# Sorting stage of a four-layer graph network: two matmuls a look-up in place of three, a 16-bit compare, two scatter items moved

## The chip, the cores and the metric

The kernel runs on one core of a Trainium2 chip, as one launch. The metric is the device time of one execution in microseconds (us), the median of three runs. Beside it stands one execution that the hardware profiler recorded; all rows of the trace are from that one. TensorE has two clock levels, 1.2 and 2.4 GHz; the profile shows the level as the granted clock, 0.50 and 1.00.

## The reference

Node features `x` (3125 x 256) pass through four layers, each a graph step and a feed-forward step, with a layer norm ahead of each. All graph steps use the same 53125 edges, given as `src` and `dst`.

```python
edge_index = jnp.stack([src, dst])
x = x + _L0_gnn_ref(_layernorm(x, axis=-1), edge_index, ...)
x = x + _L0_ffn_ref(_layernorm(x, axis=-1)[None], ...)[0]
x = x + _L1_gnn_ref(_layernorm(x, axis=-1), edge_index, edge_attr_256, ...)
...
x = x + _L2_gnn_ref(_layernorm(x, axis=-1), edge_attr_20, ..., edge_index)
...
x = x + _L3_gnn_ref(_layernorm(x, axis=-1), edge_index, ...)
```

The graph steps gather rows of the nodes at one end of each edge and sum over the edges that share the other end (`segment_sum`). Nothing in the reference sorts the edges: the kernel does so once, ahead of the first layer, so that later stages find edges with the same node beside each other.

## The kernel before

Each stage is a block with its own list of instructions for each engine. A block ends on every engine with a DRAIN and a barrier, and `Stage` adds another barrier; a stage's time is that of its longest engine.

**The sorting stage** (`place_stage`, L1690 on) finds for every edge its place in the order by `dst` (pass s = 0) and in the order by `src` (s = 1). The edges lie as 416 tiles of 128, in G = 52 groups of 8 tiles. A node number is split into a low part (7 bits) and a high part (W = 25 values).

First, `count_group` (L1791, L1795) makes for each group a table of counts, `counts[s][:, g, n, :]`: for the low part in a partition and the high part in a column, how many edges of the group's first n + 1 tiles have it. ScalarE copies it from PSUM as 16-bit floats (`keep`, L1878, L1879). The tables of pass 1 are counted between the groups of pass 0, four groups behind. `find_begins` then works out, for each group, how many edges with the same or a smaller number come before it, and keeps that offset as two 16-bit tables: `begin_hi` (rounded) and `begin_lo` (the rest).

Then each pass runs over its groups, TensorE one group ahead of the look-ups:

- `spread_lo` (L1807): two matmuls of 512 columns that make from the low bits of 4 tiles the ground for a one-hot; ScalarE's `turn` (L1886) turns it into `lot`, the one-hot of the low part.
- `look` (L1818): for each of the 8 tiles `lot` selects rows of the tables by matmuls of 25 columns that add up in PSUM: the counts of the tiles ahead in the group (none for the first tile), `begin_hi` and `begin_lo`. That makes 23 matmuls a group and 2392 over both passes.
- `compare` (L1830) and the two `mark` (VectorE L1987, ScalarE L1893) find which edges of a tile have the same number; `rank` (L1840 to L1843) counts those ahead of an edge.
- `take` on VectorE: the product of the looked-up 8 x 25 columns with `hit`, the one-hot of the high part (L1994), its reduction (L1995), and the sum with the rank, which is the edge's place (L1996). `hit` itself is made by a compare (L2013) that reads 32-bit operands and writes 16 bit.

VectorE's list for a group is `make_hot` for pass 1 (L1958, L1960, in pass 0 only), `mark` of the group, `take` of the group before, the compare into `hit`. TensorE's is spread, look of the group before, spread, look, rank of the group before, compare, and in pass 0 a `count_group` of pass 1. SEL, the PSUM tile of the look-ups, has two buffers, as have `lot`, `hit` and `after`.

**The scatters.** GpSimd meanwhile sends rows of the 256 edge features to their places: an item is 8 indirect DMAs (L1596) and a copy of the keys (L1580), one item for a group of pass 0. There are 52 items for `dst`. `dst_rows.share(n)` hands the next n of them to a stage: 25 to the sorting stage, 5 to the first graph layer (`l0_gnn_stage`, block end L506), which also scatters 8 items of the short rows for `src`, 1 to a norm stage, 21 to the first feed-forward stage, the rest to the stage after. SP's queue loads the rows of an item four items ahead (L1567).

Of the kernel before, what the change touches and what calls it, by code (L numbers as in the profile page):

```python
# [9 lines left out]
BF16 = mybir.dt.bfloat16  # L10
# [3 lines left out]
ALU = mybir.AluOpType  # L14
AX = mybir.AxisListType.X

P = 128
# [13 lines left out]
ETILES = CHUNKS * CT  # L31
# [1659 lines left out]
def place_stage(core, x, consts, keys, base, count, place, keys_f, ends, share, packing, first_rows):  # L1691
# [4 lines left out]
    G, W = ETILES // 8, TILES  # L1696
    HB = 8 * W
# [3 lines left out]
    with Stage(core, "place") as st:  # L1701
        nc, ps = core.nc, core.ps
        raw = ends[:].rearrange("p s n -> p (s n)").bitcast(I32).rearrange("p (s n) -> p s n", s=2)
        split_lo, split_hi = st.sb("split_lo", [P, 2, ETILES], BF16), st.sb("split_hi", [P, 2, ETILES])
        every_lo = st.sb("every_lo", [P, P, 8], BF16)
        lo_hot = st.sb("lo_hot", [P, 2, P, 8], BF16)
        hi_hot = st.sb("hi_hot", [P, 2, 8, W], BF16)
        hit = st.sb("hit", [P, 2, 8, W], BF16)
# [22 lines left out]
        names = ("spread", "turned", "looked", "ranked", "taken", "placed", "padded", "x_loaded", "packed")  # L1731
        spread, turned, looked, ranked, taken, placed, padded, x_loaded, packed = map(st.sem, names)
# [11 lines left out]
        with st.block() as block:  # L1744
# [35 lines left out]
            def _(pe):  # L1780
# [28 lines left out]
                def look(s, g, k):  # L1809
                    h = s * G + g  # L1810
                    if k == 0 and h >= 2:
                        pe.wait_ge(taken, h - 1)
                    pe.wait_ge(turned, h * 2 + k + 1)
                    for j in range(4):
                        t = k * 4 + j
                        what = ([counts[s][:, g, t - 1, :]] if t else []) + [begin_hi[:, g], begin_lo[:, g]]
# [97 lines left out]
            def _(dve):  # L1914
# [9 lines left out]
                ch.add(nc.vector.tensor_copy(every_lo[:], core.c("iota").unsqueeze(2).broadcast_to([P, P, 8])))  # L1924
                ch.add(nc.vector.tensor_copy(ident[:], core.c("ident")))
# [55 lines left out]

                def mark(s, g):
# [6 lines left out]
                def take(s, g):  # L1989
# [4 lines left out]
                    ch.link(nc.vector.tensor_tensor(picked, ps[:, SEL[h % 2], 0:HB].rearrange("p (t a) -> p t a", a=W), hit[:, h % 2], ALU.mult))  # L1994
# [7 lines left out]
                for s in range(2):  # L2002
                    find_begins(s)
                    for g in range(G + (BEHIND if s == 0 else 1)):
# [6 lines left out]
                        if g < G:  # L2011
                            h = s * G + g
                            ch.add(nc.vector.tensor_tensor(hit[:, h % 2], core.c("iota25").unsqueeze(1).broadcast_to([P, 8, W]),  # L2013
                                                           split_hi[:, s, g * 8:g * 8 + 8].unsqueeze(2).broadcast_to([P, 8, W]), ALU.is_equal))
# [1704 lines left out]
def gnn_ffn_kernel(nc, a, out):  # L3719
# [3 lines left out]
    with ExitStack() as ctx:  # L3723
# [23 lines left out]
        with ExitStack() as until_sums:  # L3747
            windows = Windows(core, until_sums)
            with ExitStack() as rows_on_chip:
                dst_rows.open(core, rows_on_chip, "dst_row")  # L3750
                place_stage(core, a["x"], a["consts"], (a["dst"], a["src"]), base, count, place, keys_f, ends, dst_rows.share(25), packing, first_rows)
# [115 lines left out]
```

## Time and profile before

| | us |
|---|---|
| median of three runs | 4507.1 (4505.8 to 4510.8) |
| the profiled execution as timed | 4520.5 |
| its span, first to last instruction | 4518.6 |
| mean granted clock of TensorE | 0.861 |
| sorting stage in it, by its block end | 0 to 422.9 |
| first graph layer | 422.9 to 583.8 |

In the views, PE is TensorE, PEld its weight loads, DVE VectorE, ACT ScalarE, POOL GpSimd, SP SyncE; a q behind a name is the engine's sequencer or DMA queue. In a timeline row stand the start, the duration, engine, line and operation, output and inputs, and in brackets the idle time ahead of it with what ended it. Busy times overlap between engines.

### The profile page before, as it was taken

The page shows a single profiled execution, that of the slowest core. Times are in us where ns is not written, and L with a number is a line of the kernel's source. Part 1 is how long each engine was busy: PE and PEld are TensorE (multiplying, and loading weights), DVE is VectorE, ACT ScalarE, POOL GpSimd, SP SyncE. Part 2 cuts the span into 40 slices and gives each one's busy share as a digit, 9 for nine tenths or more (in the row PEclk, how much of TensorE's full clock was granted, in tenths as well). Part 3 has the DMA queues.
Part 4 walks back from the last instruction along what each step waited for, and adds up shares of the span by engine and source line. Part 5 has one row for each costly group of instructions (what it writes and reads, how often), then busy time and mean ns, then how long its engine had stood idle before and what let it go on. Part 6 is the DMA issues. An engine that isn't in the chain of part 4 may idle for free. (4 is left out here: it accounts for less than half of the span.)

```text
span 4518.6 us, 75485 instructions
## 1 busy us (share of the span) xinstructions
PE 3633.8 (80%) x20890; PEld 2915.3 (65%) x20890; DVE 2836.9 (63%) x6154; ACT 1719.1 (38%) x3863; POOL 2510.1 (56%) x2542
## 2 busy tenths in 40 slices
PE   5997579879999999527399999479999677877288
PEld 4765457667878878425288888367777466666165
DVE  8877566458898898741488888343333345554753
ACT  3765422203333333212266666233333223333132
POOL 6885767667777777464577776200000277776300
PEclk8755779989999999758699999779999778888589
DMA  9565256279999999535488887220000167776400
GB/s 210 187 214 178 82 157 200 71 251 323 336 335 335 332 335 335 176 91 157 123 237 244 239 242 222 88 66 0 0 0 0 59 183 212 208 212 202 113 15 28
DMA packets 661732, 790.42 MB, mean 175 GB/s; under 512 B 151811, under 2 KB 584051, under 8 KB 657812
## 3 DMA queue, kind: packets, MB, share of 16 engines
q1 hardware_dynamic: 369553, 300.43, 22.6%
q0 software_dynamic: 117920, 308.04, 22.5%
q10 hardware_dynamic: 174083, 179.76, 12.9%
q8 instruction: 91, 1.49, 0.1%
q14 instruction: 85, 0.70, 0.0%
HBM read 516.89 MB, written 275.42 MB: 175 GB/s over the span
## 5 line engine op out<-in xcount | busy, mean ns | idle before, releaser
L2831 POOL DMA_INDIRECT fl_far<-x_table,fl_index x416 | 459.6, 1105 | 150.8 <-issue 126.5
L1596 POOL DMA_INDIRECT by_dst<-dst_row,place x416 | 434.9, 1045 | 182.8 <-issue 103.7
L2219 POOL DMA_INDIRECT a_far<-kv_table,a_index x416 | 440.3, 1058 | 140.8 <-issue 124.5
L2554 POOL DMA_INDIRECT a_far<-src_table,a_index x416 | 416.5, 1001 | 131.7 <-issue 123.1
L2868 PE MATMUL ps<-fl_w,fl_hid 128*128 128x256 f32 x1664 | 399.6, 383 | 25.7 <-ACT ps L2940 24.9
L3664 POOL DMA_INDIRECT starts<-p_out,p_at x25 | 24.7, 986 | 705.1 <-DMA starts<-p_zero 697.4
L2253 PE MATMUL ps<-a_w,a_edge_t 128*128 128x256 f32 x1664 | 397.2, 382 | 0.0
L2868 PEld LDWEIGHTS ps<-fl_w,fl_hid 128*128 128x128 f32 x1664 | 310.3, 191 | 70.7 <-issue 31.2
L2253 PEld LDWEIGHTS ps<-a_w,a_edge_t 128*128 128x128 f32 x1664 | 302.7, 192 | 33.1
L1223 ACT ACTIVATE f_hid<-ps,f_bn 128x320 f32<-128x320 f32 x320 | 197.6, 617 | 327.3 <-PE ps L1177 327.3
L1264 DVE SCALAR_TENSOR_TENSOR x_sb<-ps,f_cw,x_sb 128x256 f32 x200 | 96.8, 484 | 342.7 <-PE ps L1188 342.7
L2403 DVE TENSOR_TENSOR a_far<-ps,a_far 128x1024 f32<-128x1024 f32 x208 | 253.9, 1221 | 70.9 <-PE ps L2253 59.2
L2368 ACT COPY a_out<-ps 128x528 f32<-128x528 f32 x208 | 124.8, 601 | 414.6 <-PE ps L2305 414.5
L2608 PE MATMUL ps<-a_msg,a_same 128*128 128x264 f32 x832 | 265.0, 466 | 15.1 <-ACT a_msg L2627 11.4
L1625 POOL DMA_INDIRECT by_src<-a_src_row,a_src_row_place_now x208 | 211.9, 1019 | 79.5 <-issue 40.6
L2264 PE MATMUL ps<-xn_sb,a_spread 128*128 128x256 f32 x832 | 222.5, 390 | 30.5 <-issue 29.4
L2656 ACT COPY a_out<-ps 128x528 f32<-128x528 f32 x208 | 124.7, 601 | 271.6 <-PE ps L2608 271.5
L2305 PE MATMUL ps<-a_msg,a_same 128*128 128x264 f32 x832 | 222.0, 391 | 3.2 <-ACT a_out L2368 1.5
L2608 PEld LDWEIGHTS ps<-a_msg,a_same 128*128 128x128 f32 x832 | 178.2, 228 | 50.5 <-issue 20.2
L2264 PEld LDWEIGHTS ps<-xn_sb,a_spread 128*128 128x128 f32 x832 | 150.2, 190 | 74.4 <-issue 52.6
L1188 PE MATMUL ps<-f_w,f_hid 128*128 128x256 f32 x800 | 179.7, 380 | 3.9 <-ACT f_hid L1223 3.9
L3046 DVE TENSOR_TENSOR fl_msg<-ps,fl_far 128x512 f32<-128x512 f32 x208 | 142.4, 685 | 63.9 <-DMA fl_far<-x_table,fl_index 44.4
(583 smaller groups left out, 9314.3 us busy)
## 6 DMA issues: line engine op xcount, KB each, us to landing
partial<-a_out ACTq DMA_DIRECT2D x208, 546.0 KB
a_edge<-by_dst SPq DMA_DIRECT2D x104, 516.0 KB
partial_f<-fl_out ACTq DMA_DIRECT2D x26, 2056.0 KB
dst_row<-in_edge_attr SPq DMA_DIRECT2D x52, 1024.0 KB
xn_sb<-q_table SPq DMA_DIRECT2D x416, 128.0 KB
fl_keys<-key_rows SPq DMA_DIRECT2D x26, 1024.0 KB
a_keys<-local_rows SPq DMA_DIRECT2D x104, 128.0 KB
m_far<-kv_table SPq DMA_DIRECT2D x15, 640.0 KB, 7.2
```

Of the source, the lines that this page charges most:

```text
L1223: nc.scalar.activation(hid[:, e % 2, layer, m, half * HALF:(half + 1) * HALF], ps[:, n % 4, 0:HALF], ACT.Relu, bias=bn[:, layer, 2, e * KD ...
L1596: self.nc.gpsimd.indirect_dma_start(out=self.table, out_offset=bass.IndirectOffsetOnAxis(ap=self.place[:, n:n + 1], axis=0), in_=self.row[ ...
L1625: self.nc.gpsimd.indirect_dma_start(out=self.table, out_offset=bass.IndirectOffsetOnAxis(ap=self.place_now[:, k, t:t + 1], axis=0), in_=se ...
L2219: gathered[b % 4].count(nc.gpsimd.indirect_dma_start(out=far[:, b, u, :], out_offset=None, in_=kv_table, in_offset=bass.IndirectOffsetOnAx ...
L2253: last = nc.tensor.matmul(ps[:, PROJ[v], t * D:(t + 1) * D], edge_t[:, v, t, k, :], w_sb[:, k, :], start=(k == 0), stop=(k == KD - 1))
L2264: last = nc.tensor.matmul(ps[:, NEAR[v], t * D:(t + 1) * D], spread[:, b % 2, v * 2 + t, :], near[:, b % 4, v * 2 + t, :], start=True, sto ...
L2305: last = nc.tensor.matmul(ps[:, first_sum_bank(scores, v) + t, 0:SEG], same[:, s, v * 2 + t, :], msg[:, s % 2, v * 2 + t, :], start=True, ...
L2403: nc.vector.tensor_tensor(kv, e, kv, ALU.add).then_inc(added, 1)
L2554: gathered[b].count(nc.gpsimd.indirect_dma_start(out=far[:, b, u, :], out_offset=None, in_=src_table, in_offset=bass.IndirectOffsetOnAxis( ...
L2608: last = nc.tensor.matmul(ps[:, SUMS[v] + t, 0:SEG], same[:, s, v * 2 + t, :], msg[:, s % 2, v * 2 + t, :], start=True, stop=True)
L2831: gathered[q * 4 + t // 4].count(nc.gpsimd.indirect_dma_start(out=far[:, q, t, :], out_offset=None, in_=table, in_offset=bass.IndirectOffs ...
L2868: last = nc.tensor.matmul(ps[:, FILT[v], u % 2 * D:(u % 2 + 1) * D], hid[:, qb % 2, k, u * P:(u + 1) * P], w2_sb[:, k, :], start=False, st ...
```

## The change

The low part of a group's offset, `begin_lo`, is added once for each group to the seven count tables that look-ups read, by a new instruction `join` on VectorE; a look-up then needs two tables in place of three (the first tile of a group, which has no count table, reads `begin_lo` itself). TensorE waits for `join` ahead of a group's look-ups. The compare into `hit` reads 16-bit operands, `split_hi` (now 16 bit) and a new constant `every_hi`, in the layout [25, 8]; the product reads `hit` transposed for that. Two of the 52 `dst` items move from the first graph layer to the sorting stage.

```diff
-        split_lo, split_hi = st.sb("split_lo", [P, 2, ETILES], BF16), st.sb("split_hi", [P, 2, ETILES])
-        every_lo = st.sb("every_lo", [P, P, 8], BF16)
+        split_lo, split_hi = st.sb("split_lo", [P, 2, ETILES], BF16), st.sb("split_hi", [P, 2, ETILES], BF16)
+        every_lo, every_hi = st.sb("every_lo", [P, P, 8], BF16), st.sb("every_hi", [P, W, 8], BF16)
...
-        hit = st.sb("hit", [P, 2, 8, W], BF16)
+        hit = st.sb("hit", [P, 2, W, 8], BF16)
...
+                    if k == 0:
+                        pe.wait_ge(joined, h + 1)
                     pe.wait_ge(turned, h * 2 + k + 1)
...
-                        what = ([counts[s][:, g, t - 1, :]] if t else []) + [begin_hi[:, g], begin_lo[:, g]]
+                        what = [counts[s][:, g, t - 1, :] if t else begin_lo[:, g], begin_hi[:, g]]
...
+                ch.add(nc.vector.tensor_copy(every_hi[:], core.c("iota25").unsqueeze(2).broadcast_to([P, W, 8])))
...
+                def join(s, g):
+
+                    nc.vector.tensor_tensor(counts[s][:, g, 0:7, :], counts[s][:, g, 0:7, :], begin_lo[:, g].unsqueeze(1).broadcast_to([P, 7, W]), ALU.add).then_inc(joined, 1)
...
-                    ch.link(nc.vector.tensor_tensor(picked, ps[:, SEL[h % 2], 0:HB].rearrange("p (t a) -> p t a", a=W), hit[:, h % 2], ALU.mult))
+                    ch.link(nc.vector.tensor_tensor(picked, ps[:, SEL[h % 2], 0:HB].rearrange("p (t a) -> p t a", a=W), hit[:, h % 2].rearrange("p a t -> p t a"), ALU.mult))
...
                     find_begins(s)
+                    join(s, 0)
...
-                            ch.add(nc.vector.tensor_tensor(hit[:, h % 2], core.c("iota25").unsqueeze(1).broadcast_to([P, 8, W]),
-                                                           split_hi[:, s, g * 8:g * 8 + 8].unsqueeze(2).broadcast_to([P, 8, W]), ALU.is_equal))
+                            ch.add(nc.vector.tensor_tensor(hit[:, h % 2], every_hi[:], split_hi[:, s, g * 8:g * 8 + 8].unsqueeze(1).broadcast_to([P, W, 8]), ALU.is_equal))
+                        if g + 1 < G:
+                            join(s, g + 1)
...
-                place_stage(core, a["x"], a["consts"], (a["dst"], a["src"]), base, count, place, keys_f, ends, dst_rows.share(25), packing, first_rows)
+                place_stage(core, a["x"], a["consts"], (a["dst"], a["src"]), base, count, place, keys_f, ends, dst_rows.share(27), packing, first_rows)
...
-                        l0_gnn_stage(core, xt, early, first_rows, dst_rows.share(5), src_first.share(99), base, count, ends, windows, local_rows)
+                        l0_gnn_stage(core, xt, early, first_rows, dst_rows.share(3), src_first.share(99), base, count, ends, windows, local_rows)
```

## Rows read from the trace of the kernel before

**Rows 1.** Windows: stretch, busy us of PE PEld DVE ACT POOL, clock, DMA, GB/s

```profile
160.50:222.00 61.50, 51.80 (x982) 42.28 (x982) 54.75 (x152) 44.79 (x85) 49.56 (x49) 0.91 0.61 190
...
290.20:416.50 126.30, 126.30 (x2101) 86.76 (x2102) 95.10 (x247) 94.49 (x149) 73.20 (x81) 0.50 0.51 162
```

**Rows 2.** Instructions of the block-end lines: duration ns min/median/max, first and last start us

```profile
L1744 POOLq DRAIN  x1: 15282/15282/15282, 377.0 to 377.0; - x1
...
L1744 DVEq DRAIN  x1: 17/17/17, 422.7 to 422.7; - x1
...
L506 DVEq DRAIN  x1: 10/10/10, 570.5 to 570.5; - x1
...
L506 POOLq DRAIN  x1: 8540/8540/8540, 575.1 to 575.1; - x1
```

**Rows 3.** Timeline of VectorE, one group of the second pass

```profile
340.74 0.75 DVE L1987 TENSOR_SCALAR place_after<-ps,const_sb 128x512 bf16<-128x512 f32 x1 [0.28 <-PE ps L1830]
341.40 0.36 DVE L1994 TENSOR_TENSOR xn_sb<-ps,place_hit 128x200 f32<-128x200 f32 x1
341.79 0.36 DVE L1995 TENSOR_REDUCE xn_sb<-xn_sb 128x8 f32<-128x200 f32 x1
342.19 0.17 DVE L1996 TENSOR_TENSOR place<-ps,xn_sb 128x8 int32<-128x8 f32 x1
342.62 0.37 DVE L2013 TENSOR_TENSOR place_hit<-const_sb,place_split_hi 128x200 bf16<-128x200 f32 x1 [0.26 <-DVE place L1996]
343.26 0.75 DVE L1987 TENSOR_SCALAR place_after<-ps,const_sb 128x512 bf16<-128x512 f32 x1 [0.28 <-PE ps L1830]
```

**Rows 4.** Timeline of VectorE, one group of the first pass, clock 1.00

```profile
185.65 0.74 DVE L1987 TENSOR_SCALAR place_after<-ps,const_sb 128x512 bf16<-128x512 f32 x1
...
187.53 0.37 DVE L2013 TENSOR_TENSOR place_hit<-const_sb,place_split_hi 128x200 bf16<-128x200 f32 x1 [0.26 <-DVE place L1996]
187.81 0.68 DVE L1958 TENSOR_TENSOR place_lo_hot<-place_every_lo,place_split_lo 128x1024 bf16<-128x1024 bf16 x1
188.41 0.36 DVE L1960 TENSOR_TENSOR place_hi_hot<-const_sb,place_split_hi 128x200 bf16<-128x200 f32 x1
188.69 0.74 DVE L1987 TENSOR_SCALAR place_after<-ps,const_sb 128x512 bf16<-128x512 f32 x1
```

**Rows 5.** Timeline of VectorE, first and last `mark` of 13 groups, clock 0.50

```profile
115.16 0.74 DVE L1987 TENSOR_SCALAR place_after<-ps,const_sb 128x512 bf16<-128x512 f32 x1
...
161.31 0.75 DVE L1987 TENSOR_SCALAR place_after<-ps,const_sb 128x512 bf16<-128x512 f32 x1 [0.57 <-PE ps L1830]
```

**Rows 6.** Timeline of TensorE, spread and first look-ups of a group, clock 0.50

```profile
95.12 0.61 PE L1807 MATMUL ps<-place_bits_t,place_lo_bits 128*128 128x512 bf16 x1
95.52 0.23 PE L1818 MATMUL ps<-place_begin_hi,place_lot 128*128 128x25 f16 x1
95.59 0.18 PE L1818 MATMUL ps<-xn_sb,place_lot 128*128 128x25 f16 x1
...
95.72 0.18 PE L1818 MATMUL ps<-place_begin_hi,place_lot 128*128 128x25 f16 x1
```

**Rows 7.** Timeline of VectorE, its last instruction in the first graph layer

```profile
568.73 1.49 DVE L727 TENSOR_TENSOR x_sb<-x_sb,g_mix 128x1280 f32<-128x1280 f32 x1
```

**Rows 8.** Groups of VectorE by shape, 0 to 425 us: busy us, mean ns, idle before

```profile
L1979 DVE TENSOR_TENSOR xn_sb<-place_work,place_begin_hi 128x1300 f16<-128x1300 f32 x2 | 5.5, 2758 | 0.1
...
L1966 DVE TENSOR_REDUCE count<-x_sb 128x25 f32<-128x1300 f16 x1 | 2.5, 2452 | 1.2 <-ACT x_sb L1879 1.2
```

**Rows 9.** Timeline of GpSimd, first indirect DMAs of two items in a row

```profile
368.47 0.99 POOL L1596 DMA_INDIRECT by_dst<-dst_row,place  x1 [0.16 <-POOL dst_row L1580]
...
378.88 0.99 POOL L1596 DMA_INDIRECT by_dst<-dst_row,place  x1 [0.16 <-issue]
```

**Rows 10.** Windows of L1596 alone: stretch, length, GpSimd busy us (count), clock, DMA, GB/s

```profile
300.00:384.00 84.00, 63.52 (x65) 0.50 0.64 203
...
540.00:574.00 34.00, 26.53 (x19) 0.55 0.04 6
```

More of the change, by code:

```diff
@@ L1730, in place_stage @@
          compared, marked_dve, marked_act, summed, based, begun) = map(st.sem, names)
-        names = ("spread", "turned", "looked", "ranked", "taken", "placed", "padded", "x_loaded", "packed")
-        spread, turned, looked, ranked, taken, placed, padded, x_loaded, packed = map(st.sem, names)
+        names = ("spread", "turned", "joined", "looked", "ranked", "taken", "placed", "padded", "x_loaded", "packed")
+        spread, turned, joined, looked, ranked, taken, placed, padded, x_loaded, packed = map(st.sem, names)
         ids, ids_loaded = st.sb("ids", [P, 2, TILES], I32), st.sem("ids_loaded")
```

## The prediction

> **What bounds the kernel now.** The kernel is a row of stages with a barrier of all engines between them, so I read the stages the change touches one by one. First the busy time by stretch [rows 1]: in the second look-up pass of the sorting stage (290.2 to 416.5 us, 52 groups with a few us at its ends) TensorE is busy for all of 126.3 us at a granted clock of 0.50, the 1.2 GHz level, VectorE for 95.1 and ScalarE for less. In the first pass it depends on the clock: from 160.5 to 222 us 0.91 is granted and VectorE is the fuller engine.
>
> Then the end of the stages [rows 2]. A stage ends when the last engine's DRAIN at its block's line is over. In the sorting stage that is VectorE's at 422.7, while GpSimd's ended at 377.0 + 15.28 = 392.3: 30 us of slack. In the next stage, the first graph layer, it is the other way round: VectorE's comes at 570.5, GpSimd's runs from 575.1 for 8.54 and ends at 583.6. For 13.1 us that stage waits for nothing but GpSimd.
>
> Then one group on VectorE [rows 3]. From `mark` to `mark` 2.52 us pass; the starts are 0.66 (mark), 0.39 (product), 0.40 (reduction), 0.43 (sum with its semaphores) apart, and the compare into `hit` is followed by a gap of 0.28 that ends with TensorE's last compare. So TensorE sets 2.52 and VectorE has 0.28 to spare. In the first pass at the high clock `mark` comes 3.04 us after `mark` with no gap [rows 4]; VectorE sets it. Instructions that don't depend on each other start there about 0.09 before the one ahead ends (compare 0.37 long, next after 0.28; the large one-hot 0.68, next after 0.60). At the low clock 13 groups take 161.31 - 115.16 = 46.15 us, 3.55 each, and wait for TensorE [rows 5]. Reading all marks in that way, the first pass has 25 intervals set by VectorE, 24 set by TensorE, 2 early ones of about 2.55.
>
> **The change, part by part.**
>
> TensorE, the look-ups: of 23 matmuls a group 7 go (2 each for seven of the eight edge tiles in place of 3, and 2 as before for the first). They start 0.026 apart at the 1.2 GHz level (0.13 for five) [rows 6]. So 7 x 0.026 = 0.18 us a group: 2.52 becomes 2.34 in the second pass, 3.55 becomes 3.37 where TensorE sets the first.
>
> VectorE, `join`: one addition more a group, 175 elements of 16 bits, both operands in SBUF. No row shows it. The same instruction form on 32-bit data takes 0.36 for 200 elements [rows 3] and 1.49 for 1280 [rows 7]: 1.046 ns an element and a fixed 0.15. The one-hot of 1024 elements, all 16 bit, takes 0.68 [rows 4]: (0.68 - 0.15) / 1024 = 0.52 ns. So `join` lasts 0.24 (16-bit pace) to 0.33; the bound below is 0.24, since no row has a quicker two-operand element, and it can't be free, as VectorE runs its list in order. I take 0.24, since all its operands have 16 bits as those of the one-hot; with the overlap of 0.09 it adds 0.15.
>
> VectorE, the compare into `hit`: it gets the one-hot's form (all 16 bit, a run of 8 innermost), 0.15 + 200 x 0.52 = 0.25 in place of 0.37; its slot shrinks from 0.28 to 0.16. The same bounds hold: 0.12 gained, or nothing.
>
> VectorE, the product: it now reads `hit` transposed, 16 bytes between neighbours. Its bounds: 0.36 as now, or the pace of the rows that step through SBUF: a reduction of 1300 16-bit elements in 2.45 us (1.77 ns each) and a subtraction of 1300 in 2.76 (2.01 ns) [rows 8], so 0.50 to 0.55. I take 0.55, the row of the two-operand form: +0.19. The Trainium skill, "SBUF — State Buffer", section "Door 1: The DMA port swizzle", has it that "how far you can stride for free depends on dtype: 4 fp32, 8 bf16", which would leave this step of eight free; no row here shows a step as short, and rival B gives what would follow.
>
> Sum for VectorE in the second pass: 0.66 + 0.58 + 0.40 + 0.43 + 0.16 + 0.15 = 2.38, against TensorE's 2.34. The bound moves to VectorE, and a group takes 2.39: 52 x 0.13 = 6.8 us gained. In the first pass the intervals of VectorE grow by 0.19 + 0.15 - 0.12 = 0.22, 25 x 0.22 = 5.5 lost; those of TensorE lose 0.18, 24 x 0.18 = 4.3 gained (VectorE's 3.26 stays below 3.37); the two early ones gain 0.3. Together 0.9 lost.
>
> The new wait stands on TensorE's queue ahead of `look`, and behind it the second spread, `rank` and `compare`, on which `mark` waits. `join` for a group is issued at the end of VectorE's list two groups earlier, so a whole group of TensorE's time (2.34) covers it. Only the first of a pass stands ahead of `mark`; TensorE spends that time in the first spread (0.40 from its start to the first look-up) [rows 6], so I cost it at nothing; uncovered it is 0.24 twice. Setting up `every_hi` is a copy of 200 elements ahead of all work: 0.2 lost. Sorting stage: -6.8 + 0.9 + 0.2 = -5.7, it ends at 417.0.
>
> GpSimd: two items of scatters (16 indirect DMAs, two copies, and two loads on SP's queue) move from the graph layer into the sorting stage. An item takes 378.88 - 368.47 = 10.41 [rows 9], so GpSimd's DRAIN there ends at 392.3 + 20.8 = 413.1, still ahead of 417.0. SP's last load waits for scatters of the same items and comes before that DRAIN; behind it are only waits long satisfied. In the graph layer all of GpSimd's work moves 20.8 forward, its DRAIN ends at 562.8 in place of 583.6 [rows 2], and VectorE's at 570.5 is late next: 13.1 gained. That is the largest term, and it needs no gain in the sorting stage.
>
> Sum: -5.7 - 13.1 = -18.8. The profiled execution spans 4518.6 (4520.5 as timed) and becomes 4499.8; the three runs have a median of 4507.1, 13 lower. The terms are differences inside stages, so I take them off the median: **4488**.
>
> **The rivals.**
>
> A. `join` or the compare doesn't run at the 16-bit pace. For: rows of 25 elements are odd, and no row has such. With `join` at 0.33, VectorE needs 2.47 in the second pass (2.6 gained), 0.31 more in its intervals of the first (7.8 lost, 4.3 and 0.2 gained): the sorting stage loses 0.9, and the total is -12.2: 4495. With the compare at 0.37 too, VectorE needs 2.59 in the second pass (3.6 lost) and 3.47 in the first (10.8 lost where it binds, 1.9 left of TensorE's gain): about 12.8 lost in all, 4507; I give that little.
>
> B. The product stays at 0.36. TensorE's 2.34 binds, 9.4 gained in the second pass and 3.9 in the first; then GpSimd's DRAIN at 413.1 ends the stage, so only 9.6 of it counts: -22.7, 4484. Against: both stepping rows are slow.
>
> C. GpSimd's earlier end doesn't shorten the graph layer. For: VectorE's end lies only 13.1 ahead, and its last products run beside GpSimd's DMAs. Against: those products last 1.49 either way, and GpSimd has 570.5 - 562.8 = 7.7 in hand. It leaves -5.7: 4501.
>
> D, the slower side: GpSimd becomes the bound of the sorting stage, because `join` holds it up. For: from 540 to 574 us, beside VectorE's long two-operand products, its DMA instructions take 26.53 / 19 = 1.40 on average, against 63.52 / 65 = 0.98 from 300 to 384 [rows 10]. If `join` brought the 88 DMAs that remain after 290 us (114 us at 1.3) to that pace, 88 x 0.42 = 37 us later the DRAIN ends at 450, 27 behind 422.7; less 13.1, the kernel is 14 slower: 4521. It decides from 0.26 us a DMA, where the stage's end passes 422.7 + 13.1. Against: the compare, as long as `join` and also with two SBUF operands, lies beside those 65 already. This is what the Trainium skill's "GPSIMD Engine Reference", section 1 "Specifications", would have: the SBUF interfaces are shared, with contention from VectorE instructions that read two SBUF inputs.
>
> The clock is a side term. If the first pass got the low clock throughout, 20 of its intervals would be TensorE's 3.37 and not 3.26: 2.2 lost. In the second pass a higher clock would bring nothing, with VectorE at 2.38.
>
> **How the numbers follow.** Forecast (4486 to 4491) 0.5; A 0.22; B 0.12; C 0.06; D 0.04; the rest, 0.06, is clock and noise around these (the three runs span 5 us). The range runs from B less 3 for noise, 4481, to A with the low clock and slower GpSimd, 4499. A measurement of this kernel tells about 0.2% from no change, 9 us; faster than that is below 4498: forecast, A, B and half of the rest, 0.87; within 0.2%: C and the other half, 0.09; slower: D, 0.04.
>
> **What would show it.** The block-end DRAINs: graph layer ended by VectorE, about 148 us after its start, GpSimd's before it. Second pass: `mark` to `mark` 2.39 with no gap ahead of `mark`, `join` 0.24, compare 0.25, product 0.55. 1664 look-up matmuls in place of 2392. GpSimd's DRAIN in the sorting stage ahead of VectorE's. Wrong would be: a gap ahead of GpSimd's last item, `mark` still waiting for TensorE (B), or `join` above 0.3 (A).

## The result, and the profile after

The changed kernel takes 4491.1 us (median of 12 runs, 4481.2 to 4493.9) against 4504.4 for the kernel before in the same series (median of 12, 4495.8 to 4520.1): 13.4 less by the medians. The ratio of the two sets of runs is 0.9966, 95% interval 0.9956 to 0.9977. Two later series gave 0.9956 (0.9943 to 0.9969) and 0.9946 (0.9928 to 0.9964). Put on the 4504.4 the three ratios are 15.3, 19.8 and 24.3 us less. The forecast was 18.8 less, 4488.

The profiled execution spans 4489.6 (4491.4 as timed) where that of before spans 4518.6. These 29.0 us are more than the medians show. I split them at the block ends:

```profile
L1744 POOLq DRAIN  x1: 7292/7292/7292, 390.6 to 390.6; - x1
...
L1744 DVEq DRAIN  x1: 17/17/17, 413.4 to 413.4; - x1
...
L506 POOLq DRAIN  x1: 7233/7233/7233, 534.1 to 534.1; - x1
...
L506 DVEq DRAIN  x1: 10/10/10, 560.8 to 560.8; - x1
```

These rows answer to [rows 2]. The sorting stage ends with VectorE's DRAIN at 413.4 in place of 422.7: 9.3 less. In the graph layer GpSimd's DRAIN is over at 534.1 + 7.23 = 541.3, and VectorE's at 560.8 is now the last. The layer takes 560.8 - 413.4 = 147.4, where it took 583.6 - 422.7 = 160.9: 13.5 less. Together 22.8. The other 6 lie in stages that the change doesn't touch.

One group of the second pass on VectorE, after the change (start, duration, engine, line, operation, idle before):

```profile
340.28 0.75 DVE L1994 TENSOR_SCALAR place_after<-ps,const_sb 128x512 bf16<-128x512 f32 x1
340.95 0.50 DVE L2001 TENSOR_TENSOR xn_sb<-ps,place_hit 128x200 f32<-128x200 f32 x1
341.48 0.36 DVE L2002 TENSOR_REDUCE xn_sb<-xn_sb 128x8 f32<-128x200 f32 x1
341.88 0.17 DVE L2003 TENSOR_TENSOR place<-ps,xn_sb 128x8 int32<-128x8 f32 x1
342.31 0.26 DVE L2021 TENSOR_TENSOR place_hit<-place_every_hi,place_split_hi 128x200 bf16<-128x200 bf16 x1 [0.26 <-DVE place L2003]
342.49 0.25 DVE L1987 TENSOR_TENSOR xn_sb<-xn_sb 128x175 f16<-128x175 f16 x1
342.65 0.74 DVE L1994 TENSOR_SCALAR place_after<-ps,const_sb 128x512 bf16<-128x512 f32 x1
```

Beside [rows 3]: the product (L2001) lasts 0.50 where it lasted 0.36, the compare (L2021) 0.26 where it lasted 0.37, `join` (L1987) is new with 0.25. `mark` comes 2.37 after `mark`, and the gap of 0.28 ahead of it, which ended with TensorE's compare, is gone: VectorE sets the pace. In the first pass it does so in most groups:

```profile
202.42 0.75 DVE L1994 TENSOR_SCALAR place_after<-ps,const_sb 128x512 bf16<-128x512 f32 x1
...
205.67 0.75 DVE L1994 TENSOR_SCALAR place_after<-ps,const_sb 128x512 bf16<-128x512 f32 x1
```

3.25 with no gap, at a granted clock of 0.50, where before an interval was 3.04 or, waiting for TensorE, 3.55 [rows 4, 5]. Not in all groups, though. Earlier in the same stretch of low clock two intervals take 174.00 - 167.28 = 6.72, 3.36 each:

```profile
167.28 0.74 DVE L1994 TENSOR_SCALAR place_after<-ps,const_sb 128x512 bf16<-128x512 f32 x1
...
170.28 0.36 DVE L1963 TENSOR_TENSOR place_hi_hot<-const_sb,place_split_hi 128x200 bf16<-128x200 f32 x1
170.75 0.75 DVE L1994 TENSOR_SCALAR place_after<-ps,const_sb 128x512 bf16<-128x512 f32 x1
...
174.00 0.74 DVE L1994 TENSOR_SCALAR place_after<-ps,const_sb 128x512 bf16<-128x512 f32 x1
```

```profile
170.11 0.62 PE L1832 MATMUL ps<-place_bits_t 32*128 32x128 bf16 x8
```

VectorE was free at 170.64 and started `mark` at 170.75; TensorE's compare, for which `mark` waits, ran from 170.11 to 170.73. There TensorE sets the pace. Over both passes (count, busy us, mean ns, idle before):

```profile
L2001 DVE TENSOR_TENSOR xn_sb<-ps,place_hit 128x200 f32<-128x200 f32 x104 | 52.0, 500 | 0.1
...
L2021 DVE TENSOR_TENSOR place_hit<-place_every_hi,place_split_hi 128x200 bf16<-128x200 bf16 x104 | 27.6, 265 | 27.2 <-DVE place L2003 25.9 <-issue 1.3
```

The look-ups on TensorE over both passes, by shape:

```profile
L1820 PE MATMUL ps<-place_begin_hi,place_lot 128*128 128x25 f16 x832 | 70.9, 182 | 0.0
...
L1820 PE MATMUL ps<-xn_sb,place_lot 128*128 128x25 f16 x468 | 49.8, 193 | 14.0 <-issue 13.6 <-ACT place_after L1895 0.2
L1820 PE MATMUL ps<-x_sb,place_lot 128*128 128x25 f16 x364 | 34.4, 186 | 3.3 <-issue 2.9 <-ACT place_after L1895 0.2
```

832 + 468 + 364 = 1664, as the change intends.

### The profile page after: what moved, and what is told of

Its sections match the earlier page's. It is cut to its first block and busy times, and to the rows that moved or that the text cites. A ratio compares the mean times of both kernels' runs of the same rounds, so it can differ in the third digit from the quotient of the medians.

```text
span 4489.6 us, 74078 instructions
## 1 busy us (share of the span) xinstructions
PE 3604.1 (80%) x20102; PEld 2897.1 (65%) x20162; DVE 2855.0 (64%) x6259; ACT 1715.2 (38%) x3863; POOL 2478.2 (55%) x2542
## 5 line engine op out<-in xcount | busy, mean ns | idle before, releaser
L2840 POOL DMA_INDIRECT fl_far<-x_table,fl_index x416 | 448.6, 1078 | 150.7 <-issue 126.5
L1596 POOL DMA_INDIRECT by_dst<-dst_row,place x416 | 423.5, 1018 | 179.9 <-issue 101.4
L2228 POOL DMA_INDIRECT a_far<-kv_table,a_index x416 | 441.1, 1060 | 139.2 <-issue 121.5
L2563 POOL DMA_INDIRECT a_far<-src_table,a_index x416 | 415.5, 999 | 132.0 <-issue 119.5
L2877 PE MATMUL ps<-fl_w,fl_hid 128*128 128x256 f32 x1664 | 399.5, 383 | 15.3 <-ACT ps L2949 14.3
L2617 PE MATMUL ps<-a_msg,a_same 128*128 128x264 f32 x832 | 261.7, 463 | 13.8 <-ACT a_msg L2636 10.4
L2617 PEld LDWEIGHTS ps<-a_msg,a_same 128*128 128x128 f32 x832 | 175.3, 224 | 47.7 <-issue 18.8
L1177 PE MATMUL ps<-xt,f_w 128*128 x640 | 181.5, 437 | 1.6 <-DVEq L1246 1.6
```

Of the source, the lines that this page charges most:

```text
L1596: self.nc.gpsimd.indirect_dma_start(out=self.table, out_offset=bass.IndirectOffsetOnAxis(ap=self.place[:, n:n + 1], axis=0), in_=self.row[ ...
L2228: gathered[b % 4].count(nc.gpsimd.indirect_dma_start(out=far[:, b, u, :], out_offset=None, in_=kv_table, in_offset=bass.IndirectOffsetOnAx ...
L2563: gathered[b].count(nc.gpsimd.indirect_dma_start(out=far[:, b, u, :], out_offset=None, in_=src_table, in_offset=bass.IndirectOffsetOnAxis( ...
L2617: last = nc.tensor.matmul(ps[:, SUMS[v] + t, 0:SEG], same[:, s, v * 2 + t, :], msg[:, s % 2, v * 2 + t, :], start=True, stop=True)
L2840: gathered[q * 4 + t // 4].count(nc.gpsimd.indirect_dma_start(out=far[:, q, t, :], out_offset=None, in_=table, in_offset=bass.IndirectOffs ...
L2877: last = nc.tensor.matmul(ps[:, FILT[v], u % 2 * D:(u % 2 + 1) * D], hid[:, qb % 2, k, u * P:(u + 1) * P], w2_sb[:, k, :], start=False, st ...
```

## The experiments

Each run has its own profile. All numbers in this table are read in one way: a pass from the start of its first `mark` to that of its last, the sorting stage's end by VectorE's DRAIN (it was the last in all of them), GpSimd's by the end of its DRAIN there, the graph layer from VectorE's DRAIN to the last DRAIN at L506.

| run | first pass | second pass | sorting stage ends | GpSimd there | graph layer, ended by | ratio to before |
|---|---|---|---|---|---|---|
| before | 177.4 | 128.8 | 422.7 | 392.3 | 160.9, GpSimd | |
| before, again | 178.7 | 128.8 | 426.1 | 401.8 | 159.0, GpSimd | 0.9996 (0.9984 to 1.0008) |
| move alone | 173.7 | 128.8 | 420.6 | 418.0 | 146.6, VectorE | 0.9963 (0.9949 to 0.9977) |
| sums alone | 176.7 | 121.3 | 419.4 | 391.9 | 162.3, GpSimd | 0.9994 (0.9984 to 1.0004) |
| changed | 174.9 | 121.5 | 413.4 | 397.9 | 147.4, VectorE | 0.9966 (0.9956 to 0.9977) |
| changed, again | 176.1 | 121.4 | 416.0 | 411.0 | 146.1, VectorE | 0.9956 (0.9943 to 0.9969) |
| changed, third | 176.5 | 121.3 | 417.5 | 409.7 | 147.0, VectorE | 0.9946 (0.9928 to 0.9964) |
| pick as before | 173.1 | 119.5 | 408.9 | 398.7 | 148.0, VectorE | 0.9941 (0.9923 to 0.9959) |
| pick as before, again | 176.3 | 119.5 | 412.8 | 409.8 | 148.1, VectorE | 0.9961 (0.9946 to 0.9976) |
| turn on write | 200.7 | 146.5 | 464.7 | 412.9 | 145.4, VectorE | 1.0069 (1.0048 to 1.009) |
| all in 16 bit | 173.2 | 119.4 | 409.4 | 403.4 | 147.6, VectorE | 0.9941 (0.9922 to 0.996) |
| join twice | 182.9 | 129.3 | 428.8 | 397.5 | 147.0, VectorE | 0.9981 (0.9968 to 0.9994) |
| tell late | 172.9 | 119.2 | 414.0 | 411.7 | 145.5, VectorE | 0.9963 (0.995 to 0.9977) |
| tell late, move one | 173.6 | 119.4 | 411.2 | 403.9 | 147.7, GpSimd | 0.9944 (0.9931 to 0.9956) |

**Both kernels once more.** No edit. Expected of before:

> The kernel before, unchanged, to see which stages repeat. In the two profiles so far the sorting stage lost 9.3 us (422.2 to 412.9) and the first graph layer 13.6 (160.5 to 146.9), 22.9 together, while the medians of the runs lie 13.4 apart. Theory 'spread': the stages behind them vary from run to run by several us whatever the kernel (618.6 and 606.9 in the block that ends at L2790), so here the two changed stages repeat within 1.5 us and the block of L2790 is off 618.6 by 4 or more, or another by as much. Rival 'early stages vary': the sorting stage or the graph layer of this run is 4 or more shorter than 422.2 and 160.5, and the gain seen in the profiles was partly luck. Ratio to the kernel before 1.000 plus or minus 0.001 by both.

and of the changed kernel:

> The changed kernel once more. Theory 'spread': sorting stage 413 and graph layer 147 within 1.5, the blocks behind them off by several us in other places than before (L2790 anywhere from 605 to 620), ratio 0.9956 to 0.9977. Rival 'given back later': the stages behind the graph layer (3928.7 us together in the first profile of it) take 5 to 9 more than those of the two profiles of the kernel before.

The graph layer repeats within 2 us and the second pass within 0.2. The sorting stage repeats only within 3.4 (before) and 4.1 (changed), where 1.5 was expected. Two things move it: its first `mark` comes between 92.1 and 98.2 after the start over all the runs, and the first pass varies with the granted clock. With the old sums 18, 24 and 28 of its intervals waited for TensorE in three profiles, and it took 173.7, 177.4 and 178.7; in the changed kernel 3, 6 and 8 did, and it took 174.9, 176.1 and 176.5. The block that ends at L2790 in the kernel before, far behind the change, took 618.6 and 611.9 us before, 606.9, 611.6 and 609.2 after, and 628.7 and 627.4 in the runs with the pick as before and all in 16 bit. So a difference of two profiles carries some 10 us of such spread, as the theory had it; the rival that the gain was given back later has nothing for it (behind the graph layer the changed kernel took 3928.7, 3938.9 and 3934.7 us, the one before 3934.8 and 3938.5).

**Move alone and sums alone.** The two halves of the change. The first edit on before:

```diff
-... dst_rows.share(25), packing, first_rows)
+... dst_rows.share(27), packing, first_rows)
-... early, first_rows, dst_rows.share(5), ...
+... early, first_rows, dst_rows.share(3), ...
```

The second is the changed kernel with 25 and 5.

> The kernel before with the two items of scatters moved and nothing else. Theory 'two separate gains': the sorting stage stays at 422 (VectorE's DRAIN ends it; GpSimd's DRAIN comes 17 to 21 later than 392.3, at 409 to 413), the graph layer ends with VectorE's DRAIN after 147 in place of 160.5: 13 us, ratio 0.997. Rival C of the prediction: the graph layer keeps over 155 and the ratio is 0.999 to 1.000. Rival 'GpSimd ends the sorting stage without the faster sums': its DRAIN comes behind VectorE's, the sorting stage grows over 424 and the gain is under 11.

> The change without the move: 25 and 5 items. Theory 'two separate gains': the sorting stage takes 413 as after the whole change (9 us gained), the graph layer 158 to 161 and ends with GpSimd's DRAIN again; ratio 0.998. GpSimd's items in the first pass take 10.9 on average as after the change (11.4 before it). Rival 'the sums gain only together with the move': sorting stage 418 or more, ratio 0.999 to 1.000. Rival 'GpSimd gains by itself': its items, freed of clashes with VectorE's one-hots, end the graph layer 3 or more earlier than 160.5 after its start, ratio 0.9975 or less.

The block ends with the move alone:

```profile
L1744 POOLq DRAIN  x1: 9125/9125/9125, 408.9 to 408.9; - x1
...
L1744 DVEq DRAIN  x1: 17/17/17, 420.6 to 420.6; - x1
...
L506 POOLq DRAIN  x1: 7233/7233/7233, 542.0 to 542.0; - x1
...
L506 DVEq DRAIN  x1: 10/10/10, 567.1 to 567.1; - x1
```

and of the graph layer with the sums alone:

```profile
L506 DVEq DRAIN  x1: 10/10/10, 568.6 to 568.6; - x1
L506 POOLq DRAIN  x1: 8540/8540/8540, 573.2 to 573.2; - x1
```

The move alone takes the graph layer from 160 to 146.6 and the kernel 0.37% down: it is the larger part, as forecast, and needs nothing of the sums. It only just fits: GpSimd's DRAIN ends at 418.0, where 409 to 413 was expected, while VectorE's comes at 420.6. The sums alone take 7.5 us off the second pass, but the kernel's time shows 0.06% (0.16% less to 0.04% more): GpSimd still ends the graph layer, 13.1 behind VectorE's 568.6, and this layer took 1.4 to 3.3 longer than in the two profiles of before. This run was to end the sorting stage at 413 with a ratio of 0.998. It came to 419.4 and 0.9994, the numbers that the rival 'the sums gain only together with the move' had named. Nothing of that rival's mechanism is seen: the second pass takes 121.3, and 121.3 to 121.5 with the move, and GpSimd's DRAIN ended 27.5 ahead of the stage. The stage ended late because its first `mark` came at 97.3 (92.8 in the first profile of the changed kernel) and its first pass took 176.7, at the low clock throughout. So what the sums gain is shown by the pass; the kernel's time doesn't show it, and on the same chip the whole change (4506.8) and the move alone (4510.7) can't be told apart either.

**The pick as before.** The changed kernel with the old compare and the old product; tables, `join` and move stay.

```diff
-... hit[:, h % 2].rearrange("p a t -> p t a"), ALU.mult))
+... hit[:, h % 2], ALU.mult))
...
-... hit[:, h % 2], every_hi[:], split_hi[...].unsqueeze(1).broadcast_to([P, W, 8]), ALU.is_equal)
+... hit[:, h % 2], core.c("iota25").unsqueeze(1).broadcast_to([P, 8, W]), split_hi[...].unsqueeze(2).broadcast_to([P, 8, W]), ALU.is_equal)
```

> The change with the compare and the product put back as they were (32-bit compare, mask read in order); tables, join and move stay. Theory 'the compare's edit doesn't pay': in the changed kernel's trace the product went from 0.36 to 0.50 and the compare's slot from 0.28 to 0.18, a net loss of 0.04 a group, so the second pass (first mark to last mark, 121.4 us) falls to TensorE's forecast floor of 2.34 a group, 120.0 to 120.7, and the first pass (174.9 and 176.1) by about 2: 3 us in all, ratio 0.9950 where the changed kernel has 0.9956. Rival 'the compare's edit pays': the second pass grows to 122.5 or more, VectorE's slots don't add up as read.

VectorE's groups by shape (busy us, mean ns, idle before):

```profile
L2020 DVE TENSOR_TENSOR place_hit<-const_sb,place_split_hi 128x200 bf16<-128x200 f32 x104 | 38.4, 369 | 27.6 <-DVE place L2002 25.7 <-issue 1.8
...
L2000 DVE TENSOR_TENSOR xn_sb<-ps,place_hit 128x200 f32<-128x200 f32 x104 | 36.8, 354 | 0.1
```

The second pass falls from 121.4 to 119.5. The 16-bit compare gains 0.10 a group and costs the product 0.15: this part of the change was a small loss. It was run again beside the changed kernel on one chip:

> The change with the compare and the product as before it, once more, beside the changed kernel. Theory 'the compare's edit costs 4 us': second pass 119.5 plus or minus 0.2, first pass 172.5 to 174, sorting stage 2.5 to 6 us shorter than in the run beside it; the median of the timed runs 1 to 9 us lower. Rival 'the 4 us were the clock's': the passes' difference to the run beside it is under 1.5 us in all.

> The changed kernel a third time, beside the next run on the same chip. Both theories: second pass 121.4 plus or minus 0.2, first pass 174.5 to 177, sorting stage 412 to 417, graph layer 145 to 148.

The second pass is again 1.8 shorter; the first is 176.3 against 176.5, where 172.5 to 174 was expected. The granted clock was 0.50 in nearly all of it in both runs, and 14 (pick as before) and 8 (changed) of the intervals waited for TensorE, which the edit doesn't touch. The median of the timed runs was to be 1 to 9 us lower than the changed kernel's and was 7.6 higher. The timed ratios, 0.9961 against 0.9946 here and 0.9941 before, overlap: 2 to 4 us can't be told in this kernel's time, and no version of these is shown to beat the changed kernel.

**Turning the mask where it is written.**

```diff
-... hit[:, h % 2], every_hi[:], ...
+... hit[:, h % 2].rearrange("p t a -> p a t"), every_hi[:], ...
```

with `hit` as [8, 25] and the product reading it in order.

> The change with the mask turned where it is written: the 16-bit compare writes with a step of 50 bytes, the product reads in order. Theory 'only reading with a step costs': compare 0.26 as in the changed kernel, product 0.36 as before the change; VectorE needs 2.36 - 0.14 = 2.22, TensorE sets the second pass at about 2.34 (120 to 120.7 us in place of 121.4, a gap ahead of mark returns), the first pass loses up to 0.14 in its 50 intervals where TensorE doesn't hold it: 170 to 174. Rival 'the step costs on whichever side it is': compare 0.40 or more, product 0.36, the second pass as in the changed kernel or longer. Ratio 0.994 to 0.995 by the theory, 0.9956 to 0.997 by the rival.

```profile
L2021 DVE TENSOR_TENSOR place_hit<-place_every_hi,place_split_hi 128x200 bf16<-128x200 bf16 x91 | 97.3, 1070 | 23.8 <-DVE place L2003 23.0 <-issue 0.8
...
L2001 DVE TENSOR_TENSOR xn_sb<-ps,place_hit 128x200 f32<-128x200 f32 x90 | 31.5, 350 | 0.0
```

(A few records are missing, so the counts are below 104.) The product is back at 0.35, but the compare that writes with steps of 50 bytes takes 1.07, four times as long: the second pass grows to 146.5 and the kernel is slower than before. My theory here was wrong, and the rival's 0.40 far too low.

**All in 16 bit, in the old order.** `every_hi` as [8, 25], the group's value repeated along the run of 25, for the mask and for the count one-hot:

```diff
-... nc.vector.tensor_tensor(hi_hot[:, h % 2], core.c("iota25").unsqueeze(1).broadcast_to([P, 8, W]),
+... nc.vector.tensor_tensor(hi_hot[:, h % 2], every_hi[:],
...
-... split_hi[...].unsqueeze(1).broadcast_to([P, W, 8]), ALU.is_equal)
+... split_hi[...].unsqueeze(2).broadcast_to([P, 8, W]), ALU.is_equal)
```

> The change with the mask in its old order and both compares of 200 elements (mask and count one-hot) all in 16 bit, the group's own value repeated along the run of 25. Theory 'the pace hangs on the width': both compares 0.26 and the product 0.36, VectorE needs 2.22 a group in the second pass, TensorE sets it at 2.34 (120 to 120.7 us), and the first pass, with the one-hot 0.1 shorter too, takes 166 to 174. Rival 'the pace hangs on what is read along the run': with a value repeated along the run the compares stay at 0.36, VectorE needs 2.32 and the passes are those of the run with the pick as before.

```profile
L2021 DVE TENSOR_TENSOR place_hit<-place_every_hi,place_split_hi 128x200 bf16<-128x200 bf16 x104 | 38.3, 369 | 27.2 <-DVE place L2003 24.8 <-issue 2.4
...
L1963 DVE TENSOR_TENSOR place_hi_hot<-place_every_hi,place_split_hi 128x200 bf16<-128x200 bf16 x104 | 37.4, 359 | 0.0
L2001 DVE TENSOR_TENSOR xn_sb<-ps,place_hit 128x200 f32<-128x200 f32 x104 | 36.8, 354 | 0.1
```

0.369 with all operands in 16 bit, and 0.369 with 32-bit ones in the run with the pick as before: the rival holds. The width alone buys nothing; the changed kernel's 0.26 came from both operands stepping along a run. The odd length of the runs of 25 isn't the reason either: `join` steps along such runs in both operands and takes 0.25 for 175 elements, the 16-bit pace.

**`join` twice.** A second addition of the same shape and types, written to a tile that nothing reads:

```diff
+ ch.add(nc.vector.tensor_tensor(aside[:, g % 2], begin_lo[:, 0:7], begin_lo[:, g].unsqueeze(1).broadcast_to([P, 7, W]), ALU.add))
```

> The change with a second addition of join's shape and types in each group, writing to a place that nothing reads, to price join and to see whether it holds GpSimd up. Theory 'join costs its slot and nothing else': VectorE's interval grows by 0.16 to 0.17, the second pass from 121.4 to 129.8 plus or minus 0.6, the first from 175 to 183, and GpSimd's indirect DMAs in the second pass keep a mean of 0.99 us, those of the first pass 1.02 to 1.10; the kernel is 14 to 17 us slower than the changed one, ratio 0.999. Rival D of the prediction, 'join holds GpSimd up': the DMAs' mean in the second pass rises to 1.1 or more and GpSimd's DRAIN comes more than 10 us later than 398 to 411.

The added instruction, and GpSimd's indirect DMAs beside it from 300 to 384 us (stretch, length, busy us and count, clock, DMA share, GB/s):

```profile
L1989 DVE TENSOR_TENSOR place_aside<-xn_sb 128x175 f16<-128x175 f16 x104 | 25.9, 249 | 0.0
```

```profile
300.00:384.00 84.00, 63.73 (x65) 0.50 0.64 204
```

The second pass grows by 7.9 and the interval by 0.16; the indirect DMAs stay at 63.73 / 65 = 0.98, as with no `join` at all [rows 10], and GpSimd's DRAIN comes at 397.5. Rival D is out.

**Telling late.** Based on the pick as before: VectorE issues the next compare and `join` before it waits for its sum and raises the two semaphores.

```diff
-                    ch.link(nc.vector.tensor_tensor(place[...], ps[:, SEL[h % 2], RANK], before, ALU.add))
+                    ch.add(nc.vector.tensor_tensor(place[...], ps[:, SEL[h % 2], RANK], before, ALU.add))
+                def tell():
+                    ch.settle()
                     dve.sem_inc(taken, 1)
                     dve.sem_inc(placed, 1)
...
                             join(s, g + 1)
+                        if 1 <= g <= G:
+                            tell()
```

> The run with the pick as before, and in it VectorE no longer waits for its sum: the compare and join of the next group are issued first, and the two semaphores of the group that is done come behind them. In that run VectorE set every interval (2.34 in the second pass, 3.20 in the first, no gap ahead of mark), 0.26 of each being the gap behind the sum. This takes 0.2 to 0.3 off VectorE and so lays bare what TensorE needs with 16 look-ups a group. Theory 'TensorE is right behind, as forecast: 2.34 at the 1.2 GHz level': the second pass stays at 119 to 120, a gap of 0.2 to 0.3 returns ahead of mark, and the first pass gets shorter only where TensorE's clock is high or by at most 4 in all. Rival 'TensorE needs well under 2.34': the second pass falls to 106 to 112 and the first to 162 or less; then GpSimd, whose DRAIN came at 398.7 in that run, ends the stage or comes within 5 of it.

> The same with one item moved and not two (26 and 4). Theory 'one item is enough': GpSimd's DRAIN in the graph layer comes 10 to 13 later than after the whole change (127.7 from its start there, so 138 to 141) and still ahead of VectorE's 147, so that layer stays at 145 to 148 and the sorting stage ends at most 10 earlier on GpSimd's side; time equal to the run with two items within 0.1%. Rival 'the moved item costs more than its own length': as in the kernel before, where GpSimd's DMAs beside VectorE's long products took 1.40 on average, the last ones fall behind 541, the layer is ended by GpSimd and takes over 149.

VectorE with two items moved, around one group of the second pass, and two of the first at the low clock:

```profile
330.98 0.75 DVE L1993 TENSOR_SCALAR place_after<-ps,const_sb 128x512 bf16<-128x512 f32 x1 [0.27 <-PE ps L1832]
...
332.43 0.17 DVE L2002 TENSOR_TENSOR place<-ps,xn_sb 128x8 int32<-128x8 f32 x1
332.51 0.35 DVE L2023 TENSOR_TENSOR place_hit<-const_sb,place_split_hi 128x200 bf16<-128x200 f32 x1
332.79 0.25 DVE L1986 TENSOR_TENSOR xn_sb<-xn_sb 128x175 f16<-128x175 f16 x1
333.32 0.75 DVE L1993 TENSOR_SCALAR place_after<-ps,const_sb 128x512 bf16<-128x512 f32 x1 [0.28 <-PE ps L1832]
```

```profile
129.39 0.75 DVE L1993 TENSOR_SCALAR place_after<-ps,const_sb 128x512 bf16<-128x512 f32 x1 [0.46 <-PE ps L1832]
...
132.53 0.75 DVE L1993 TENSOR_SCALAR place_after<-ps,const_sb 128x512 bf16<-128x512 f32 x1
...
136.10 0.75 DVE L1993 TENSOR_SCALAR place_after<-ps,const_sb 128x512 bf16<-128x512 f32 x1 [0.32 <-PE ps L1832]
```

The gap behind the sum has gone (the compare starts 0.08 after it) and comes back ahead of `mark`, ended by TensorE's compare. `mark` to `mark` is 2.34 as ever: that is TensorE with 16 look-ups at the 1.2 GHz level. In the first pass at that level two intervals take 136.10 - 129.39 = 6.71, 3.36 each. So TensorE stood 0.03 to 0.04 behind VectorE in the changed kernel (2.37 in the group shown, 2.38 as the mean of the pass), and nothing that is taken off VectorE alone gains more than that in the second pass.

With one item moved, the graph layer again:

```profile
L506 POOLq DRAIN  x1: 7887/7887/7887, 551.0 to 551.0; - x1
...
L506 DVEq DRAIN  x1: 10/10/10, 557.0 to 557.0; - x1
```

GpSimd ends it at 558.9, 1.9 behind VectorE: 147.7, about as long as with two. The theory, GpSimd at 138 to 141 and behind it VectorE, failed. The rival saw rightly that GpSimd would end the layer, though not that it would take over 149. One item more in this layer moves GpSimd's end, counted from the layer's start, from 128.9 in the run that tells late with two items moved to 147.7: 18.8, nearly twice an item's 10.4. Where it comes from shows in the stretches of the indirect DMAs. In the changed kernel they end at 534, in this one they run on to 552, in the kernel before to 574:

```profile
512.00:534.00 22.00, 15.77 (x16) 1.00 0.08 13
```

```profile
530.00:552.00 22.00, 16.22 (x12) 0.51 0.04 6
```

```profile
541.00:574.00 33.00, 25.84 (x18) 0.54 0.04 6
```

(changed, one item moved, before.) 0.99 each up to 534, 1.35 and 1.44 beside VectorE's long instructions behind it. A mean hides that they are of two kinds. Two of each engine, in the kernel before:

```profile
553.88 2.32 DVE L725 TENSOR_REDUCE g_mix<-g_parts 128x320 f32<-128x1280 f32 x1
555.01 0.99 POOL L1596 DMA_INDIRECT by_src<-src_first_row,place  x1 [0.30 <-issue]
556.23 1.49 DVE L727 TENSOR_TENSOR x_sb<-x_sb,g_mix 128x1280 f32<-128x1280 f32 x1
556.30 2.28 POOL L1596 DMA_INDIRECT by_src<-src_first_row,place  x1 [0.30 <-issue]
```

In this last stretch of three profiles (both of the kernel before, and one item moved) 24 DMAs took over 1.1 us, and all 24 overlapped a two-input product (L723, L727); of the 27 shorter ones 6 did. The reductions (L725), longer still but with one input, overlapped 12 of the 24 and 16 of the 27. So the delay goes with the products and not with how busy VectorE is. That is read from the traces; no run took the products away.

## Why the prediction was right

The time fell in the two stages where it was forecast, and for the reasons forecast: TensorE has less to do, VectorE then sets the second pass, and GpSimd no longer ends the graph layer. Four sizes were off: the product, the first pass, and GpSimd's end in both stages.

**TensorE, -0.18 a group: right.** The forecast was 2.34 in the second pass and 3.37 in the first at the low clock; the run that tells late measured 2.34 and 3.36.

**`join`, 0.24 and a slot of 0.15: right.** 0.25 in the trace, and doubling it lengthened the interval by 0.16. Rival A's first half is out.

**The compare, 0.25: right** (0.265 mean), so rival A's second half is out as well. But the ground that I gave was half of it: that all operands have 16 bits. The run all in 16 bit shows that this alone leaves it at 0.369. The one-hot that I took as the nearest row has runs of 8 along which both operands step, and so had the changed compare; that was the part that counted. The Trainium skill, "VectorE: DVE Perf Modes", section "What auto-detection actually checks", asks for 16-bit tensors with a step of one; the three compares here agree with it (0.265 with steps of one, 0.369 with a repeated value or 32 bits).

**The product, 0.36 to 0.50 or 0.55: the bounds right, the choice 0.05 too high.** It took the lower of the two rows, 0.50. VectorE's group came to 2.37 all the same (mean of the pass 2.38) for a forecast 2.38 to 2.39, because the slots of the compare (0.18 for 0.16), of `join` and of `mark` (0.01 each) were longer: the sum is nearer than its terms, and that is luck. Rival B, by which the product stays at 0.36, is out; with it TensorE would have set the second pass, at the 119.2 of the run that tells late, 2 us less. The sentence of the Trainium skill that I weighed ("SBUF — State Buffer", "Door 1: The DMA port swizzle": 8 bf16 are free), taken to mean a step of eight, is not borne out: reading with steps of 8 took 0.50 for 0.35 in order. The measurement decides. It agrees with the sentence ahead of that one on the page, by which each access that crosses to a new line of 16 bytes pays: steps of 16 bytes cross every time.

**Sorting stage, -5.7 forecast, -8.8 measured** (422.7 and 426.1 before, 413.4, 416.0 and 417.5 after, by their means). The second pass gave 7.4 for a forecast 6.8. The first was to lose 0.9 and was 2.2 shorter on average. That is inside what the clock does to it: before, three profiles had 173.7 to 178.7. The term was counted from one profile, with its 25 and 24 intervals, and another profile has other counts; the changed kernel varies less (174.9 to 176.7 with the new sums), because its intervals differ less between the two levels: 3.25 and 3.36, where they were 3.04 and 3.55. The prediction's side term of 2.2 for a first pass at the low clock throughout was about right: the third profile, nearly all at 0.50, took 1.6 more than the first.

**Graph layer, -13.1 forecast, -13.1 measured** (160.9 and 159.0 before, 147.4, 146.1 and 147.0 after), ended by VectorE as forecast; rival C is out.

**GpSimd: off in both stages, without effect on the time.** In the sorting stage its DRAIN was to end at 413.1 and ended at 397.9, 411.0 and 409.7, and with the move alone at 418.0. I added two items at 10.41 to the end of before, but its items in the first pass don't take 10.4: they took 11.4 on average before and 10.9 after, as its indirect DMAs are longer there:

```profile
100.00:285.00 185.00, 143.60 (x128) 0.64 0.62 200
```

```profile
100.00:285.00 185.00, 141.09 (x133) 0.58 0.66 208
```

(indirect DMAs in the first pass, before and changed: 1.12 and 1.06 each.) It is the sums that shorten them: with the sums alone the mean is 1.02 and an item 10.7, with the move alone 1.14 and 11.6. The long ones lie beside VectorE's one-hots (last section). I saw such a clash only as rival D, at `join`. The start of its items varies too: the first copy (L1580) stands at 99.6 and 110.9 in the two profiles of before, at 99.9, 112.6 and 111.5 in those of the changed kernel. Its DRAIN ends 8.6 behind the last of these DMAs before the change and 2.6 to 3.9 behind it after. That goes with the number of items in the stage and not with the sums: 8.6 to 9.2 with 25 or 26 items, the sums alone among them, 2.5 to 3.9 with 27, the move alone among them. Why wasn't tried and stays open. In the graph layer I shifted GpSimd's end by the items' own 20.8; it came 33.0 earlier (160.9 to 127.9), 12.2 more. About 8 of that are the 18 DMAs at 1.44 that no longer ran beside the long products, 1.3 is a shorter DRAIN, and the rest isn't accounted for. I had those slow DMAs in [rows 10] and used them against `join`, and didn't see that moving the work would take them out of that place. VectorE ended the layer either way.

**The range and the sum.** The sum of the profile's terms is -21.9, of the timed ratios -15 to -24, of the medians of the first series -13.4. The forecast of -18.8 lies between, and the runs don't fix the size any closer. That 4491.1 came within 3 of 4488 is in part luck: the kernel before stood at 4504.4 in that series and not at the 4507.1 from which I took the 18.8; from 4504.4 it would have been 4485.6.

## What to carry to other kernels

Read for every stage which engine's last instruction ends it and how far the next one is: moving queue work from a stage that it ends into a stage where it has slack paid more than the arithmetic, and the price of a moved item is not its length but that of the place it leaves and the place it goes to. When a compare is turned to get the 16-bit pace, the turn has to be read or written by someone: here the reader paid 0.15 for a gain of 0.10, and in the run that turned it on the write the writer paid 0.8. And take a term that hangs on the granted clock from more than one execution, or give it the spread of one.

## What the runs showed of the hardware

- Writing 200 16-bit values with steps of 50 bytes took 1.07 us on VectorE, writing them in order 0.265; reading 200 with steps of 16 bytes 0.50, in order 0.35.
- A compare of 200 elements, all 16 bit, took 0.369 with a value repeated along the run and 0.265 with both operands stepping along it; with 32-bit operands 0.369.
- GpSimd's indirect DMA takes 0.98 to 0.99 beside `join` and the 200-element compares. In the first pass of the kernel before, 44 of 128 lasted over 1.1, and 41 of these overlapped the one-hot of 1024 elements (L1958 and the like), of the 84 shorter ones 20; in the changed kernel 20 of 133 lasted that long and 18 of these overlapped it, of the 113 shorter ones 50. So an overlap alone doesn't make one long. The one-hots are as many and as long as before, so it hangs on how the two rhythms meet; that was read from the traces and not tried. Behind 541 us, where products of 1280 32-bit elements run, the mean was 1.44; those that met a product took up to 2.29, those that met only the one-input reductions 0.99. Beside the compares of 1.07 us in the run that turned the mask on the write an item took 11.5 in the second pass, in place of 10.4.
- A sorting stage of one and the same code ended up to 4 us apart, and a later block of the kernel took 607 to 629 us: 0.2% of this kernel is less than the spread of two executions.
